# A new step table for the first stage of a decoder layer: self-attention interleaved with the K and V projections of cross attention

## The diff under test

Only the table AT and the order and lags of the five lists change. The same instructions run on the same engines, on the same tiles, the same number of times. On PE, `v` moves from step -6 to -5 and to the head of the list, `v_turn` from step 0 to 1 and ahead of `turn`, and `cv` from behind `proj` to the end of the list (its first use from step 4 to 3). On ACT, `exp_odd` moves from ahead of `turn` to behind it, and `v_turn_out` from step 1 to the end of step 0. On POOL, `rope_lo` of the keys comes one step earlier. On DVE, `v_turn_out` comes ahead of `exp_even`, `ct_out` behind it, `cv_out` and `rope_lo` behind others. On the DMA queue, `spread` moves from steps -4, 1, 3, 4 to -3, 1, 5, 8 and up in the list, `cs` from 4 to 0. Some steps of `w`, `ct` and `ct_next` move by one or two.

```diff
@@ -431,77 +431,77 @@
             "ln": (-10, -10, -10, -9),
             "lnT": (-10, -10, -8, -7),
             "proj": (-6, -6, -3, 1, 5),
-            "spread": (-4, 1, 3, 4),
-            "v": (-4,),
+            "spread": (-3, 1, 5, 8),
+            "v": (-5,),
             "v_turn": (0,),
-            "ct": (2, 2, 3, 4),
-            "ct_next": (1, 1, 10, 15),
+            "ct": (2, 2, 3, 3),
+            "ct_next": (2, 2, 9, 13),
             "ck": (6, 7, 8, 9, 12, 13, 15, 15),
-            "cv": (4, 4, 5, 5, 11, 14, 14, 16),
-            "w": (1, 1, 3, 3, 6, 6, 7, 8, 8, 9, 9, 10, 12, 12, 14, 15),
-            "cs": (4,),
+            "cv": (3, 4, 5, 5, 11, 14, 14, 16),
+            "w": (1, 2, 3, 3, 5, 6, 7, 8, 9, 9, 10, 10, 12, 12, 13, 15),
+            "cs": (0,),
         }
         ON_SP = (
             ("w", "w", 0),
+            ("spread", "spread", 0),
             ("ct_next", "ct_next", 0),
+            ("krope", "ck", 2),
+            ("cs", "cs", 0),
             ("cv_out", "cv", 1),
-            ("cs", "cs", 0),
-            ("spread", "spread", 0),
-            ("krope", "ck", 2),
         )
         ON_PE = (
+            ("v", "v", 0),
             ("pv", "unit", 2),
+            ("v_turn", "v_turn", 1),
             ("turn", "unit", 1),
             ("score", "pair", 0),
             ("proj", "proj", 0),
+            ("dense", "dense", 0),
+            ("lnT", "lnT", 0),
+            ("ck", "ck", 0),
+            ("y", "y", 0),
             ("cv", "cv", 0),
-            ("dense", "dense", 0),
-            ("v", "v", -2),
-            ("lnT", "lnT", 0),
-            ("y", "y", 0),
-            ("v_turn", "v_turn", 0),
-            ("ck", "ck", 0),
         )
         ON_ACT = (
             ("lnT_out", "lnT", 1),
             ("krope", "ck", 3),
+            ("w", "w", 0),
             ("proj_out", "proj", 1),
             ("ck_out", "ck", 1),
-            ("w", "w", 0),
+            ("dense_out", "dense", 1),
             ("cv_out", "cv", 1),
-            ("v_turn_out", "v_turn", 1),
-            ("dense_out", "dense", 1),
-            ("exp_odd", "odd", 0),
             ("turn", "unit", 1),
             ("exp_even", "even", 0),
+            ("rope_hi", "proj", 2),
             ("ct_out", "ct", -1),
-            ("rope_hi", "proj", 2),
+            ("exp_odd", "odd", 0),
+            ("v_turn_out", "v_turn", 0),
         )
         ON_POOL = (
-            ("rope_lo", "proj", 4),
-            ("lnT_out", "lnT", 1),
+            ("rope_lo", "proj", 3),
             ("krope", "ck", 2),
             ("w", "w", 0),
             ("proj_out", "proj", 1),
             ("ck_out", "ck", 1),
+            ("lnT_out", "lnT", 1),
         )
         ON_DVE = (
             ("exp_odd", "odd", 0),
-            ("ct_out", "ct", 0),
+            ("v_out", "v", 1),
             ("rope_lo_rest", "proj", 4),
             ("lnT_out", "lnT", 1),
+            ("v_turn_out", "v_turn", 1),
             ("exp_even", "even", 0),
-            ("v_turn_out", "v_turn", 1),
+            ("ct_out", "ct", 0),
             ("krope", "ck", 3),
-            ("v_out", "v", 0),
             ("proj_out", "proj", 1),
+            ("rope_lo", "proj", 3),
+            ("dense_out", "dense", 1),
+            ("y_out", "y", 1),
             ("cv_out", "cv", 1),
-            ("rope_lo", "proj", 3),
             ("ln", "ln", 0),
-            ("dense_out", "dense", 1),
             ("norm", "norm", 0),
             ("ck_out", "ck", 1),
-            ("y_out", "y", 1),
             ("turn", "unit", 1),
         )
```

## The computation

```python
x = x + self_attention(layernorm(x))          # 32 heads of 16, 8 key/value heads, rope, causal
x = x + cross_attention(layernorm(x), ctx)    # 32 heads of 128, 8 key/value heads, rope, mask
x = x + ffn(layernorm(x))                     # silu(gate) * up, 512 -> 1792 -> 512, int4 weights with scales

def self_attention(h):
    qkv = h @ w_qkv.T + b_qkv                 # q: 32 x 16, k and v: 8 x 16
    q, k = rope(q), rope(k)
    p = softmax(where(causal, q @ k.T / 16, lowest))
    return (p @ v) @ w_dense.T + b_dense

def cross_attention(h, ctx):                  # the first stage computes only k and v of it
    k, v = rope(ctx @ Wk), ctx @ Wv
    ...
```

## Where the time went without the edit

| | |
|---|---|
| time, median of 3 runs (lowest to highest) | 1824.28 us (1822.49 to 1824.91) |
| profiled execution, its own time / span in the trace | 1824.28 / 1822.5 us |
| PE busy | 1688.2 us, 93% of the span |
| VectorE (DVE) busy | 1220.7 us, 67% |
| ScalarE (ACT) busy | 1120.0 us, 61% |
| GpSimd (POOL) busy | 863.3 us, 47% |
| the first stage in the trace | about 56 to 520 us |

### One profiled run, no edit

The page is one execution under the profiler, slowest core; times in us unless marked ns, Lnnn a source line. Parts: engine busy times, 40 slices in busy tenths (PEclk is TensorE's granted clock), DMA queues, the critical chain, the costliest instruction groups (busy, mean ns, idle before and its releaser), DMA issues. The chain is left out here.

```text
span 1822.5 us, 36520 instructions
## 1 busy us (share of the span) xinstructions
PE 1688.2 (93%) x12240; PEld 1260.2 (69%) x12240; DVE 1220.7 (67%) x1971; ACT 1120.0 (61%) x2845; POOL 863.3 (47%) x662
## 2 busy tenths in 40 slices
PE   4589999999867999999999999999999789999998
PEld 3367777777655777777877777877877546555555
DVE  6578788878745555564565566456566777787786
ACT  2468687686725566656656556566655566666664
POOL 0337275462613454454444445445445156666665
PEclk9699999999988999999999999999999899999999
DMA  6233333233240111110111111011101121111102
GB/s 226 76 101 108 111 106 109 90 111 116 90 142 9 41 47 35 46 46 12 46 46 40 41 34 58 12 46 46 35 24 35 47 59 36 41 46 41 35 1 92
DMA packets 101553, 113.10 MB, mean 62 GB/s; under 512 B 11968, under 2 KB 69952, under 8 KB 100800
## 3 DMA queue, kind: packets, MB, share of 16 engines
q1 hardware_dynamic: 96448, 110.18, 19.2%
q10 hardware_dynamic: 4992, 1.48, 0.3%
HBM read 87.52 MB, written 24.12 MB: 61 GB/s over the span
## 5 line engine op out<-in xcount | busy, mean ns | idle before, releaser
L1468 ACT ACTIVATE pr_x<-psX,mx_x 128x64 f32<-128x64 f32 x512 | 152.4, 324 | 144.3 <-DVE mx_x L1545 144.3
L1500 POOL TENSOR_TENSOR swx<-swx,sinx 128x512 f32<-128x512 f32 x128 | 166.0, 1297 | 133.0 <-ACT swx L1451 132.8
L114 PE MATMUL psX<-xtx_h,wq_h 128*128 128x512 f32 x512 | 208.3, 407 | 3.9 <-issue 3.9
L1509 POOL TENSOR_TENSOR pr_x<-pr_x,rinv_x 128x512 f32<-128x512 f32 x64 | 66.8, 1043 | 306.0 <-DVE rinv_x L1551 306.0
L1503 POOL TENSOR_TENSOR t1x<-t1x,swx 128x512 f32<-128x512 f32 x128 | 178.3, 1393 | 63.5 <-DVE t1x L1530 49.2
L114 PE MATMUL psX<-wo_h,ot_h 128*128 128x512 f32 x512 | 206.3, 403 | 0.0
L116 PE MATMUL psX<-xtx_h,wq_l 128*128 128x512 f32 x512 | 201.6, 394 | 0.0
L115 PE MATMUL psX<-xtx_l,wq_h 128*128 128x512 f32 x512 | 201.5, 394 | 0.0
L116 PE MATMUL psX<-wo_h,ot_l 128*128 128x512 f32 x512 | 200.1, 391 | 0.0
L115 PE MATMUL psX<-wo_l,ot_h 128*128 128x512 f32 x512 | 199.5, 390 | 0.0
L1716 PE MATMUL psF<-xtf_h,wgu 128*128 128x512 f16 x448 | 171.1, 382 | 12.3 <-ACT gate_a L1761 3.8
(11 more groups left out here) (208 smaller groups left out, 4802.4 us busy)
## 6 DMA issues: line engine op xcount, KB each, us to landing
w_raw<-in_wv SPq DMA_DIRECT2D x32, 256.0 KB, 2.8
w_raw<-in_wk SPq DMA_DIRECT2D x32, 256.0 KB, 3.2
v_scratch<-v_out SPq DMA_DIRECT2D x32, 256.0 KB, 3.4
k_scratch<-k_out SPq DMA_DIRECT2D x32, 256.0 KB, 2.9
stage_x<-in_wq SPq DMA_DIRECT2D x32, 256.0 KB, 2.8
k_x<-k_scratch SPq DMA_DIRECT2D x32, 256.0 KB, 3.4
v_x<-v_scratch SPq DMA_DIRECT2D x32, 256.0 KB, 3.5
stage_x<-in_wo SPq DMA_DIRECT2D x32, 256.0 KB, 2.6
```

The lines of the kernel that those rows point to most:

```text
L114: nc.tensor.matmul(out, wh, xh, start=first, stop=False)
L1468: last = nc.scalar.activation(pr[:, o:o + S], psS[n][:, c * S:(c + 1) * S], ACT.Exp, bias=mx[:, n * 8 + c:n * 8 + c + 1], accum_out=sums[: ...
L1500: nc.gpsimd.tensor_tensor(sw[:, o:o + GT], sw[:, o:o + GT], sinx[:, c:c + GT], ALU.mult).then_inc(s_t2.sem, 1)
```

## Expected

The prediction took TensorE (PE) to set the time in the first stage, so only its idle time could be won back. Sum: 1824.3 - 5 - 1 + 2 = 1820.3 us; predicted 1820 us, range 1811 to 1828.

## On the chip

Run time went up by 0.93%.

The kernel after takes 1840.63 us (median, 1840.12 to 1841.3) against 1824.3 us before: ratio 1.0093, 95% interval 1.0076 to 1.011, slower by 16 us. The profiled execution took 1839.37 us, its span is 1837.5 us.

A forecast was written before the change was run, and what follows sets the result against it.

The forecast's parts named there:

- It wins back waits for PSUM banks: First stage, steady part: moving cv and v spreads uses of three banks, winning about 5 of 11 us PE idle.
- Later key spreads stand behind fewer waits: First stage: later spreads meet fewer DMA queue waits, and head transposes precede the odd exponential: perhaps 1 us gained.
- ScalarE will wait at the end of step 0, and the odd exponentials come late: First stage, four groups: ScalarE waits for a transpose PE issues in step 1, odd exponential later: about 2 us lost.
- The forecast way to the slow side: First stage: PE waits at each second transpose, 32 odd units at 0.25 us, costing 8 us, about 1828 us; slower: 0.18.

## Looking back

### Why the prediction was wrong

The prediction was 1820 us, a gain of 4 us; the kernel took 1840.63 us, a loss of 16.

**The main cause.** The first stage works on four groups of tokens. In each of the three passages from one group to the next, two loads of context tiles (`ct_next`) are issued too late. The change moves them from step 1 to step 2, and in the changed lists that puts them behind the last K and V stores and a weight chunk in the one DMA queue. In the first passage they were issued at 203.5 instead of 195.9 us, with TensorE (PE) at the same place in its list. ScalarE stood for them 10.8 us in three waits, where it had no such wait before. Behind these waits in ScalarE's list stands the split of the turned attention output into a high and a low part, which the dense product needs, and so TensorE's waits for the low part grew from 3.5 us in 3 to 15.9 us in 12. The three long ones, 3.26, 2.73 and 2.80 us, were each followed by a product of 12 matmuls that took 4.57 or 4.58 us instead of about 3.0.

With only the step of these loads put back, the changed kernel took 1.0029 of the time before instead of 1.0093, 11.7 us of the 17 us that 0.93% makes. With the loads left at step 2 and only the stores of K and V a step later it took 1.0025; the stretch that holds the stall, from the scores of pair 2 of a group to those of pair 3 (a group has pairs 0 to 7 of attention units), became 10.5 us shorter over the three passages, against 12.0 us with the loads put back. Neither interval touches that of the changed kernel. The late step needs the changed lists to do harm: the same steps of the context rows in the lists before measured 0.9987.

The Trainium skill, in "DMA: Bandwidth & Descriptors", section "Anatomy of one DMA — SWDGE (gpsimd) path", says that DMA engines do not wait on semaphores, and that any such wait happens on the issuing sequencer before dispatch. The trace agrees for this queue: in the changed kernel its issuing sequencer (SyncE) waited 2.0 us for VectorE to finish a K block before it issued the store at 200.5 us, and the loads listed behind were issued at 203.5.

**"It wins back waits for PSUM banks": the waits went, the idle time did not.** The steps moved on TensorE were expected to win about 5 of 11 us of steady idle time. The wait for the V eviction, 5.1 us, vanished (the products that waited there were the q and k projections of self-attention, one in each passage, and not K and V products, as the prediction had read), and the waits for the transposed input and the layer norm fell from 5.8 to 3.7 us, together 7.2 us. But even with the context loads on time TensorE idled 13.1 us from 160 to 460 us, against 11.7 before: 4.9 us of shorter waits for the split attention output and 3.2 us for the transposed probabilities had taken the place of the old ones. So the term of 5 us was not won. From the scores of pair 1 to those of pair 3, the passages did become shorter with the loads on time, 29.5, 29.5 and 29.4 us against 31.1, 31.1 and 29.5 before. That is 3 us, and it matches the clock rather than the banks: in the first two passages before, the projection behind the wait for the V eviction took 4.62 and 4.60 us (granted clock 0.64 from 303.0 to 307.8 us), and with the loads on time it took 3.02.

**"Later key spreads stand behind fewer waits": the step that failed.** This looked only at the spreads. The same queue carries the context loads, the weight chunks and the stores, and the rows for those had moved too. No term of the sum had a price for a load that lands late. The profile before had what such a price needs: the loads were issued at 195.94 us and took 2.6 to 4.1 us to land, and ScalarE took up the first tile at 204.11, so there were 4 to 5.6 us of slack. The change moved the issue by 7.6 us, more than that. The gain of 1 us that the step promised is not seen either: from the first scores to those of pair 3 the first group took 28.7 us before and 28.9 after.

**"ScalarE will wait at the end of step 0, and the odd exponentials come late": seen, but not the loss.** ScalarE did wait for the transposed V, 5.2 us in three waits. But with ScalarE's list alone put back the changed kernel took 1848.73 us, 1.0142 of the time before. The forecast way to the slow side, stalls of TensorE at each second transpose worth 8 us, did not show: between 160 and 460 us no row of TensorE's waits names an exponential of ScalarE.

**The clock was left out of the price of a stall.** After the 3.26 us stall of the first passage the granted clock read 0.66 over five us, a mix of the 2.4 GHz level and the lower one of 1.2 GHz, and 12 matmuls took 4.58 instead of about 3.0 us. 3.26 us of idle time so cost 3.26 + 4.58 - 3.0 = 4.8 us. The Trainium skill, in "TensorE: Matmul & The Clock Gate", section "What's actually happening", says that the throttled state is the default and activity releases it; that the clock dropped behind a stall agrees with it. It also drops behind smaller ones here: before the change, 1.71 us of waiting for the V eviction were followed by a projection, 12 matmuls of the same size, that took 4.62 us.

**What stays open.** About 0.3%, 5 us, of the loss remains with the loads on time. In that kernel the stretch between the scores of pairs 6 and 7 took 10.5, 12.2 and 12.5 us in the first three groups, against 8.9 before, 8.4 us in sum, and gains elsewhere gave part of it back. From 160 to 540 us ScalarE waited 17.5 us in 8 for weight chunks, against 5.2 us in 5 before. Putting the steps of the chunks back as well shortened this stretch by 7.4 us in the three groups and lengthened the one before it by 5.3, and the time stayed at 1.0029. With ScalarE's old order, and the context loads late, the stretch took 9.3, 9.3 and 10.3 us and the one before it 17.0 us each, 3.1 us less for both together than in the changed kernel, so ScalarE's order has a part in it. It was not put back with the loads on time, and which of the changed orders makes up the rest was not isolated.

### What to carry to other kernels

When a schedule moves loads by a step, list what the issuing queue does between the old place and the new one, and compare the shift with the slack from landing to first use; here the shift was 7.6 us and the slack at most 5.6. Read the queue's timeline for every kind of transfer in it, not only for the one that looks blocked. A stall on a helper engine that has the critical split further down its list can reach the main engine nearly whole (3.95 us became 3.26), and the clock can add half as much again. A helper's waits have no fixed price, though: with the stores a step later ScalarE waited 17.6 us for store buffers, and that kernel was no slower than the one with the loads put back. And a named wait that vanishes is a gain only if the idle time of the main engine falls with it.

### What the hardware showed that was not expected

The same wait can be followed by a slow product or not. Before the change TensorE waited for the V eviction for 1.71, 1.70 and 1.72 us in the three passages, and the same product behind it took 4.62, 4.60 and 3.06 us. Between kernels it is the same: in the changed kernel a product with V waited 1.15 us, and the K product behind it took 3.06 us; with the context loads put back it waited 1.05 us, and this K product took 4.60 us. So two nearly equal schedules can differ by 1.5 us at such a place by the clock alone.

Less idle time is not always less time, either. From 160 to 460 us TensorE idled 17.2 us with the stores a step later and 13.1 us with the loads put back, at a granted clock of 1.00 and 0.99, and the two kernels took 1.0025 and 1.0029 of the time before.
